# Two chunks lead and are normalised during the load, the other two alternate in the last 27 steps

**Trace summary.** The page is one execution under the profiler, slowest core; times in us unless marked ns, Lnnn a source line. Parts: engine busy times, 40 slices in busy tenths (PEclk is TensorE's granted clock), DMA queues, the critical chain, the costliest instruction groups (busy, mean ns, idle before and its releaser), DMA issues.

```text
span 180.9 us, 3792 instructions
## 1 busy us (share of the span) xinstructions
PE 165.1 (91%) x1400; PEld 83.4 (46%) x1400; DVE 147.6 (82%) x247; ACT 152.4 (84%) x155; POOL 14.9 (8%) x34
## 2 busy tenths in 40 slices
PE   7979969999999999999999999999989899999930
PEld 2765634534354455555444444455434354454420
DVE  4796979897999789988877777998868778998782
ACT  3279966969699699999989988899978779999953
POOL 6000000000000000000000000000000005980040
PEclk9999999999999999999999999999999999999996
DMA  5999999999999999999999999999999999996105
GB/s 181 421 440 427 435 424 427 433 417 435 424 422 431 424 427 424 435 415 427 435 417 438 420 431 404 422 422 420 417 420 417 426 416 411 405 409 252 62 0 174
DMA packets 8738, 70.04 MB, mean 387 GB/s; under 512 B 913, under 2 KB 1937, under 8 KB 3857
## 3 DMA queue, kind: packets, MB, share of 16 engines
q1 hardware_dynamic: 8448, 69.55, 92.2%
q10 hardware_dynamic: 272, 0.26, 0.4%
HBM read 68.76 MB, written 1.05 MB: 386 GB/s over the span
## 4 chain that ended last, share of the span: by engine, by line
DMA 46%; PE 39%; DVE 6%; issue 2%; ACT 2%; SPq 2%; POOLq 1%; POOL 0%; DVEq 0%
DMA adj_sb<-in_adj_dram 46%; PE sums L310 21%; PE bits L291 14%; DVE marks L431 4%; PE sums L274 4%; ACT y L407 1%; DVE marks L439 1%; POOLq L104 1%; SPq L201 1%; ACT weights L373 1%; DVE ss L478 0%; ACT sq L388 0%; PE sums L320 0%; DVE rest L452 0%; SPq L196 0%
## 5 line engine op out<-in xcount | busy, mean ns | idle before, releaser
L373 ACT ACTIVATE weights<-bits,start 128x1024 int16<-128x1024 f32 x128 | 138.6, 1111 | 15.9 <-PE bits L291 14.6
L310 PE MATMUL sums<-weights,parts 128*64 128x512 bf16 x792 | 107.5, 379 | 0.0
L431 DVE TENSOR_SCALAR marks<-adj_sb 128x2048 bf16<-128x2048 f32 (+1 forms) x70 | 78.6, 1123 | 12.0 <-issue 10.8
L291 PE MATMUL bits<-marks,rule 128*64 128x512 bf16 x528 | 79.7, 381 | 7.2 <-DVE marks L439 5.5
L310 PEld LDWEIGHTS sums<-weights,parts 128*64 128x64 bf16 x792 | 45.9, 110 | 39.5
L439 DVE TENSOR_SCALAR marks<-weights 1x1024 int16<-1x1024 int16 x128 | 49.9, 417 | 12.4 <-ACT weights L373 4.5
L291 PEld LDWEIGHTS bits<-marks,rule 128*64 128x64 bf16 x528 | 28.5, 110 | 43.9 <-DVE marks L439 16.1
L249 POOL TENSOR_TENSOR sq<-sq 128x256 f32<-128x256 f32 (+5 forms) x6 | 6.5, 1084 | 147.7 <-ACT sq L388 147.3
L274 PE MATMUL sums<-xT_sb,centre 128*64 128x512 f32 x16 | 7.5, 1029 | 0.0
L362 ACT ACTIVATE support<-sums,scale 128x512 f32<-128x512 f32 x4 | 2.7, 687 | 5.5 <-PE sums L268 5.5
L326 PE MATMUL bits<-warm 128*128 128x512 bf16 x12 | 5.3, 632 | 1.2 <-DVE warm L455 1.2
(11 more groups left out here) (53 smaller groups left out, 28.6 us busy)
## 6 DMA issues: line engine op xcount, KB each, us to landing
adj_sb<-in_adj_dram SPq DMA_DIRECT2D x20, 2048.0 KB, 20.1
adj_sb<-in_adj_dram SPq DMA_DIRECT2D x18, 1024.0 KB, 21.6
adj_sb<-in_adj_dram SPq DMA_DIRECT2D x12, 512.0 KB, 19.6
out_dram<-y SPq DMA_DIRECT2D x3, 256.0 KB, 2.2
xT_sb<-in_xwb_dram SPq DMA_DIRECT2D x1, 571.5 KB, 5.7
xT_sb<-in_xwb_dram SPq DMA_DIRECT2D x1, 526.0 KB, 3.9
last_sb<-in_adj_last_dram SPq DMA_DIRECT2D x1, 512.0 KB, 4.7
out_dram<-y ACTq DMA_DIRECT2D x1, 256.0 KB, 2.7
```

Source lines behind the costliest of these rows:

```text
L291: last = mm(bits[rows, s % 2, lo:lo + H], rule[:, rows], marks[s // 2 % MRING][:, m:m + H], start=True, stop=True)
L310: last = mm(sums[h * D:(h + 1) * D, c], parts[:, k, u, a], w[:, h * H:(h + 1) * H], start=(b == NB - 1 and a == 0), stop=(b == 0 and a == ...
L373: nc.scalar.activation(weights[s % WRING][:, 0:width], bits[:, s % 2, 0:width], ACT.Relu, bias=b0[:, 0:1]).then_inc(weighed, 1)
L431: v.tensor_scalar(marks[s // 2 % MRING][:, lo:lo + size * C], adj_sb[:, slot:slot + size].rearrange("p s e -> p (s e)"), 0.0, None, ALU.no ...
```

**Old kernel.**

| what | before |
|---|---|
| time, median of 3 | 182.44 us (182.39 to 182.47) |
| the profiled execution: its own time, its span | 182.67 us, 180.9 us |
| PE busy | 165.1 us (91%) |
| ACT busy | 152.4 us (84%) |
| DVE busy | 147.6 us (82%) |
| read from HBM | 68.76 MB |
| rate in 80 to 100 us of the span | 424 GB/s |
| mark, 2 steps in one (mean with the single ones) | 1.12 us, 70 times |
| carry | 0.42 us, 128 times |
| weigh | 1.11 us, 128 times |
| granted clock of TensorE, 20 to 175 us | 1.00 |

**Computes.**

```python
# x (4096, 64), adj (4096, 4096) of zeros and ones, weight (64, 64), bias (64), all float32
support = x @ weight
mask = (adj != 0)
rank = cumsum(mask, axis=1)
deg  = rank[:, -1:]
k    = minimum(deg, 100)
pos  = rank - (deg - k)
w    = mask * where(pos > 0, 0.5 ** (k - pos), 0)
h    = x + w @ support + bias
out  = layernorm(h, axis=-1, eps=1e-5)      # no scale, no shift
```

**Patch.** The order of the steps is new. After four rounds of all chunks, chunk 0 gets 3 of 7 steps and chunk 1 gets 2 of 7 until chunk 0 is done (step 82); then chunk 1 gets 3 of 7 until it is done (step 104); steps 105 to 131 alternate between chunks 2 and 3. Copy, turn, square and sum of chunks 0 and 1 are put behind fixed steps; all sums of squares are DVE's. Chunk 0 is normalised after step 106, chunk 1 after step 131's carry. The splitting of the fifth group of support (split_step(4)) moves from loop positions 19 to 23 to positions 14 to 18. In the end, chunk 2's product comes ahead of the last two of chunk 3; ACT and DVE normalise one half of chunk 2 each.

```diff
-    for n in range(4):
-        take(0, 1, 2, 3)
-    other = 0
-    while left[0] >= 0:
-        take(0, 1 + other % 3, 1 + (other + 1) % 3)
-        other += 2
-    while other % 3:
-        take(1 + other % 3)
-        other += 1
-    while left[1] >= 0:
-        take(1, 2, 3)
+    for c in (0, 1, 2, 3) * 4:
+        take(c)
+    for lead, turns in ((0, (0, 1, 2, 0, 1, 0, 3)), (1, (1, 2, 3, 1, 2, 1, 3))):
+        n = 0
+        while left[lead] >= 0:
+            take(turns[n % 7])
+            n += 1
+    while left[2] >= 0 or left[3] >= 0:
+        take(2 if left[2] >= left[3] else 3)
...
-    COPY0, TURN0, SQUARE0 = 106, 110, 113
+    COPY, TURN, SQUARE, SUM, NORM0 = (88, 110), (92, 114), (95, 117), (98, 122), 106
...
-            for n, c in enumerate((0, 3, 2)):
+            for n, c in enumerate((0, 1, 3)):
...                                           # POOL
-            pool.wait_ge(squared, 1)
-            for n in range(6):
-                w = D >> n + 1
...
-                gp.tensor_tensor(sq[:, 0:TC, 0:w], sq[:, 0:TC, 0:w], sq[:, 0:TC, w:2 * w], ALU.add).then_inc(summed_pool, 1)
...
+            for c in range(2):
+                tiles = slice(c * TC, (c + 1) * TC)
+                pool.wait_ge(summed, c + 1)
+                gp.tensor_scalar(var[:, tiles], ss[:, tiles], 1.0 / D, EPS, ALU.mult, ALU.add).then_inc(varied_pool, 1)
+                pool.wait_ge(varied_pool, c + 1)
+                gp.tensor_tensor(rstd[:, tiles], var[:, tiles], mhalf[:], ALU.pow).then_inc(powered, 1)
...                                           # PE
-                if s == TURN0:
-                    turn(0)
+                if s in TURN:
+                    turn(TURN.index(s))
             count(STEPS - 1)
+            product(STEPS - 2)
             product(STEPS - 3)
-            product(STEPS - 2)
             product(STEPS - 1)
-            turn(1)
             turn(2)
             turn(3)
...                                           # ACT
-                if s == SQUARE0:
-                    square(0)
-            for c in range(1, 3):
-                act.wait_ge(multiplied, final[c] + 1)
-                nc.scalar.activation(hT[:, c], sums[:, c], ACT.Identity, bias=bias_c[:, 0:1]).then_inc(copied_act, 1)
-            for c in range(1, CH):
+                if s in SQUARE:
+                    square(SQUARE.index(s))
+            act.wait_ge(multiplied, STEPS - 2)
+            nc.scalar.activation(hT[:, 2], sums[:, 2], ACT.Identity, bias=bias_c[:, 0:1]).then_inc(copied_act, 1)
+            for c in range(2, CH):
                 square(c)
...
-            act.wait_ge(powered, 2)
-            for n in range(TC // 2):
+            act.wait_ge(stepped, 5)
+            for n in range(TC // 4):
                 for h in range(2):
-                    r = TC + 2 * n + h
-                    nc.scalar.activation(y[:, 1, h, n, :], h_ps[1][:, n, h], ACT.Copy,
+                    r = 2 * TC + 2 * n + h
+                    nc.scalar.activation(y[:, 2, h, n, :], h_ps[2][:, n, h], ACT.Copy,
                                          scale=rstd[:, r:r + 1]).then_inc(normed_act, 1)
-            act.wait_ge(normed_act, TC)
-            act.dma_start(out_rows[:, :, TC // 2:TC, :], y[:, 1]).then_inc(out_done, 16)
+            act.wait_ge(normed_act, TC // 2)
+            act.wait_ge(normed, 4)
+            act.dma_start(out_rows[:, :, TC:3 * TC // 2, :], y[:, 2]).then_inc(out_done, 16)
...                                           # DVE
-                if s == COPY0:
-                    copy(0)
+                if s in COPY:
+                    copy(COPY.index(s))
+                if s in SUM:
+                    sum_squares(SUM.index(s))
+                if s == NORM0:
+                    norm(0, 0)
             for s in range(SINGLES, STEPS):
                 mark(s, 1)
                 carry(s)
-            norm(0)
+                if s in SUM:
+                    sum_squares(SUM.index(s))
+            norm(1, 0)
...
-            for c in range(1, CH):
+            for c in range(2, CH):
                 sum_squares(c)
...
-            norm(3)
-            norm(2)
+            norm(3, 0)
+            dve.wait_ge(normed_act, TC // 2)
+            norm(2, TC // 4)
```

More of the change, by code:

```diff
@@ L11, in _schedule, with take @@
     steps = []
-    def take(*chunks):
-        for c in chunks:
+    def take(c):
+        if left[c] >= 0:
             steps.append((left[c], c))
             left[c] -= 1
-    for n in range(4):
-        take(0, 1, 2, 3)
-    other = 0
-    while left[0] >= 0:
-        take(0, 1 + other % 3, 1 + (other + 1) % 3)
-        other += 2
-    while other % 3:
-        take(1 + other % 3)
-        other += 1
-    while left[1] >= 0:
-        take(1, 2, 3)
+    for c in (0, 1, 2, 3) * 4:
[7 more added lines that the diff above has]
+        take(2 if left[2] >= left[3] else 3)
     assert left == [-1] * 4
@@ L87, in gnn_decay_resnorm_kernel @@
             after[before[s]] = s
-    assert final == [100, 129, 130, 131]
+    assert final == [82, 104, 130, 131] and max(after[e] - e for e in after) <= WRING
     RES0, RES_STEP = 12, 8
@@ L181, in gnn_decay_resnorm_kernel @@
         multiplied = sem("multiplied")
-        summed_pool, varied_pool = sem("summed_pool"), sem("varied_pool")
+        varied_pool = sem("varied_pool")
         summed = sem("summed")
@@ L243, in _ @@
             pool.wait_ge(mhalf_done, 2)
-            pool.wait_ge(squared, 1)
-            for n in range(6):
-                w = D >> n + 1
-                if n > 0:
-                    pool.wait_ge(summed_pool, n)
-                gp.tensor_tensor(sq[:, 0:TC, 0:w], sq[:, 0:TC, 0:w], sq[:, 0:TC, w:2 * w], ALU.add).then_inc(summed_pool, 1)
[L250 to L258, removed]
+            for c in range(2):
[4 more added lines that the diff above has]
+                gp.tensor_tensor(rstd[:, tiles], var[:, tiles], mhalf[:], ALU.pow).then_inc(powered, 1)
         @block.tensor
@@ L314, in turn @@
             def turn(c):
-                if c in (1, 2):
-                    pe.wait_ge(copied_act, c)
+                if c == 2:
+                    pe.wait_ge(copied_act, 1)
                 else:
-                    pe.wait_ge(copied, 1 if c == 0 else 2)
+                    pe.wait_ge(copied, min(c, 2) + 1)
                 for n in range(TC // 2):
@@ L392, in _ @@
                 weigh(s)
-                if s == SQUARE0:
-                    square(0)
-            for c in range(1, 3):
-                act.wait_ge(multiplied, final[c] + 1)
-                nc.scalar.activation(hT[:, c], sums[:, c], ACT.Identity, bias=bias_c[:, 0:1]).then_inc(copied_act, 1)
-            for c in range(1, CH):
+                if s in SQUARE:
[3 more added lines that the diff above has]
+            for c in range(2, CH):
                 square(c)
-            act.wait_ge(summed, 3)
+            act.wait_ge(summed, 4)
             act.wait_ge(mhalf_done, 2)
             nc.scalar.activation(root[:], ss[:, 2 * TC:], ACT.Sqrt, scale=4.0 / D, bias=eps[:, 0:1]).then_inc(rooted, 1)
-            act.wait_ge(powered, 2)
-            for n in range(TC // 2):
+            act.wait_ge(stepped, 5)
+            for n in range(TC // 4):
                 for h in range(2):
-                    r = TC + 2 * n + h
-                    nc.scalar.activation(y[:, 1, h, n, :], h_ps[1][:, n, h], ACT.Copy,
+                    r = 2 * TC + 2 * n + h
+                    nc.scalar.activation(y[:, 2, h, n, :], h_ps[2][:, n, h], ACT.Copy,
                                          scale=rstd[:, r:r + 1]).then_inc(normed_act, 1)
-            act.wait_ge(normed_act, TC)
-            act.dma_start(out_rows[:, :, TC // 2:TC, :], y[:, 1]).then_inc(out_done, 16)
+            act.wait_ge(normed_act, TC // 2)
+            act.wait_ge(normed, 4)
+            act.dma_start(out_rows[:, :, TC:3 * TC // 2, :], y[:, 2]).then_inc(out_done, 16)
         @block.vector
@@ L478, in sum_squares, with norm @@
                 v.tensor_reduce(ss[:, tiles], sq[:, tiles, :], AX.X, ALU.add).then_inc(summed, 1)
[L480 to L483, removed]
+            def norm(c, lo):
+                if c < 2:
+                    dve.wait_ge(powered, c + 1)
                 dve.wait_ge(turned, c + 1)
[L485 to L488, removed]
+                v.tensor_tensor(y[:, c, :, lo:].rearrange("p h r d -> p r h d"),
+                                h_ps[c][:, lo:],
+                                rstd[:, c * TC + 2 * lo:(c + 1) * TC].rearrange("p (r h) -> p r h", h=2)[:, :, :, None].broadcast_to(
+                                    [P, TC // 2 - lo, 2, D]), ALU.mult).then_inc(normed, 1)
             for s in range(CH, SINGLES, 2):
@@ L500, in _ @@
                     split_step(3, n - 14)
-                if 19 <= n < 24:
-                    split_step(4, n - 19)
+                    split_step(4, n - 14)
                 if s == 24:
                     dve.wait_ge(bias_out, 1)
-                if s == COPY0:
```

(7 more changed lines are left out.)

**Estimate beforehand.** The prediction took the load to set the pace up to the last steps. The tail saves 0.9 us and slower catching up gives back 0.95, so 182.5 us, range 181.4 to 183.4.

**Outcome.** Slower: a run takes 2.7% more time than it did.

| what | before | after |
|---|---|---|
| time, median of 6 | 182.36 us | 187.53 us |
| ratio to before, 95% interval | | 1.0272 (1.0257 to 1.0286) |
| the profiled execution: its own time, its span | 182.67, 180.9 us | 187.64, 185.9 us |
| last count (step 131) starts | 169.47 us | 175.23 us |
| last store is issued | 177.80 us | 183.33 us |

What follows compares the result with a forecast made beforehand.

Steps and rivals of the forecast that it cites:

- Up to the last steps the load sets the pace, and the slots hide short delays: Whole load: a 512 KB step takes 1.24 us; twenty slots hide short engine delays, so the last step lands as now.
- The loop of two steps: From step 105: ACT's weights, carry, count and hand-offs take 2.23 us per two steps, 1.12 a step.
- Thirteen steps from 118, the sum and the rest of the side work bring the last count 0.9 to 1.0 late: Steps 118 to 131: thirteen steps of 1.12 us, a 0.62 sum and 0.2 more put the last count near 170.4.
- The copy, the norm and the square leave another 0.2: Near the end: copy at step 110, norm at 106 and square at 117 delay the last count another 0.2 us.
- The last store starts 0.9 us earlier, counted from the last count: Tail after the last count: fewer sums and less scaling start the last store 0.9 us earlier.
- A sum fewer: Tail: DVE sums for two chunks instead of three, 0.62 us each; after waiting for the third chunk, 0.45 us saved.
- The scaling: Tail: ACT normalises four row tiles, not eight, 0.88 us less; DVE's half tile costs about 0.4; roughly 0.45 saved.
- The strongest way to faster: Last steps: added work fits DVE and ACT gaps, last count within 0.2 us of 169.47, 181.6 us; faster given 0.40.
- the slower case: Last steps: the loop takes 1.16 us a step instead of 1.12, giving 183.1 us; slower given 0.33.

Runs made afterwards that it cites:

- the order alone: The kernel before with the new order of the steps and nothing else, old tail kept: 185.81 us, ratio 1.0182.

**Why the prediction was wrong.**

**The main cause.** In the new order a step of a chunk often comes two steps after the one before it, where the old order had three to five. DVE works in a fixed order, so a carry that waits for ACT's weights holds up the next pair's marks (1.2 us), these hold up the next carry, and PE counts 1.65 us after the last count and not 1.08. With the marks put between the two carries of a pair, and nothing else moved, the changed kernel took 183.88 us and not 187.42: 3.5 of the 5.1 us lost were this block. Its last count came 3.8 us earlier for it; at step 36 the gain was 1.8 us, at step 104 2.0, and at step 118 4.2, so 2.2 us of it arose in the first 14 of the alternating steps. A second part is the work of the two leading chunks put beside the load: without it the new order had its last count 2.6 us earlier, and in the new order there is hardly any wait for the load left that could take it up. The two parts overlap, as 3.8 and 2.6 are more than the 5.8 us by which the last count is late.

**"Up to the last steps the load sets the pace, and the slots hide short delays": this is the step that failed.** The prediction started its sum at step 118, with a count at 155.0 as before. In the changed kernel that count starts at 159.8, so 4.9 of the 5.8 us by which the last count is late were lost before the sum began. The slots did hide the delays from the load, which kept its rate and ended at 167.9 us, before at 168.2; they did not give the time back to the engines. Before, DVE's marks waited 10.8 us for data between 22 and 176 us, the slack that absorbs a delay; after, 1.1 us. The loop of two steps was seen, but it was applied to the last 27 steps alone, although the diff shows distances of two in both lead phases, and the order of carry and marks on DVE was left out of it. By step 36 the delay was already 2.4 us.

**"Thirteen steps from 118, the sum and the rest of the side work bring the last count 0.9 to 1.0 late": right in size for those steps.** From the count of step 118 to that of 131 it took 15.4 us after and 14.5 before, 0.9 more. The parts were not those of the sum: with the order alone this stretch took 14.8 us, so the order cost 0.3 us and not 0.1, and the rest 0.6 and not 0.8. That they add up to the forecast is partly luck. The loop of two steps was forecast at 2.23 us and took 2.28 near the end, with the order alone as in the whole change.

**"The copy, the norm and the square leave another 0.2": less than that where the load leaves slack, more where it does not.** The order alone, without the new places of copies, norms, sums and squares, had its last count 3.1 us late, the whole change 5.8; that work and the rest of the change cost 2.6 us. Nearly the same work as spare additions in the old order cost nothing that can be measured, 182.4 against 182.35 us, with about 3.1 us of DVE's time added. So its price is a matter of the order it stands in. Which engine's share of it costs most, DVE's, PE's added turn or ACT's added square, was not tried.

**"The last store starts 0.9 us earlier, counted from the last count": mis-sized, it was 0.23 us** (8.10 against 8.33). A sum fewer was to save 0.45; the last one still ended 5.7 us after the last count, for two things that cancel. From the end of the last products to the end of the last sum it took 2.87 us and not 3.13, so 0.26 was saved; there the last chunk's chain (copy 0.75, transposes 0.66, square 0.60, sum 0.69 us) runs one by one, and a sum fewer on DVE can't shorten that. But the products ended 2.81 us after the last count and not 2.56. The change puts the product of step 130 first, which has to wait for the weights that ACT finishes at 175.86, so the last products start 0.68 us after the last count and not 0.45; the prediction gave this reordering no term. The same steps at the same distance, 1.13 us, but with the old order of the products, started them 0.45 after it (173.04 against 172.59). The scaling brought 0.8 us less on ACT, less 0.5 for DVE's half tile behind it and 0.1 before it starts, near 0.2 where 0.45 was forecast. From the issue of the store to the end of the span it took 2.6 us and not 3.1; the whole tail gained 0.8 us.

**The strongest way to faster, the work of the last steps fitting into gaps of DVE and ACT,** did not occur, and the slower case that was named, a loop of 1.16 us a step, gave 183.1: it, too, started from step 118. Nothing in the range allowed for a delay brought along.

The waiting itself is as the Trainium skill has it: its page "Perfetto Trace Analysis", section "DVE / Act Engine Instruction (TENSOR_ADD, Activation, etc)", draws a VectorE or ScalarE instruction as waiting for its semaphores in a FIFO in front of the engine. The trace agrees: marks whose data had landed at 87.21 us started at 91.58, right after a carry that DVE had waited 1.12 us for.

What stays open: of the 1.5 us that the kernel with the marks between the carries is slower than before, the share of the two-step loop and that of the side work were not separated. Its last count was 2.0 us late, of which 1.3 arose from step 118 on. From step 120, where marks and carries alternate singly and the edit changed nothing, it lost 0.8 us, as the changed kernel did; the order alone lost 0.2 there. This points to the work beside the load as the larger part in these steps, but that work was not taken out of this kernel.

**What to carry to other kernels.**

When an order of work is changed, take the distance between a result and its next use for every phase, not for the last one alone, and write down what stands behind the waiting instruction on its engine: the cost of a wait is the wait and what it holds up. Buffered data show that a load isn't stopped; whether the engines can catch up is read from how long they still wait for the load. Side work is free only as long as there are such waits, so count them before placing it, and measure a distance and a placement apart.

**What the runs showed of the hardware.**

Nothing in the chip's behaviour was unexpected. Three placements of the same marks instruction in the changed kernel (after the pair before, ahead of both its carries, between them) gave 187.42, 186.75 and 183.88 us with the same work and the same granted clock (0.99 each); the place ahead of both carries made the kernel before 1.85 us slower.
